# Moving two loop starts by one place, and the transposes of the values to the place beside the Gelu

**Profile.** One profiled execution on the slowest core, in us unless ns is written; L12 is line 12 of the kernel. 1 busy time (PEld: TensorE's weight loads), 2 busy tenths in 40 slices (PEclk: granted clock), 3 DMA queues, 4 the chain that ended last, 5 costly groups with the idle time before them and its releaser, 6 DMA issues.

```text
span 4933.6 us, 70260 instructions
## 1 busy us (share of the span) xinstructions
PE 4135.6 (84%) x17522; PEld 1484.2 (30%) x17522; DVE 3823.1 (77%) x4863; ACT 3729.7 (76%) x6655; POOL 2382.7 (48%) x3621
## 2 busy tenths in 40 slices
PE   3798788888888888888888888888888888888887
PEld 1233222332233233223323322322332232233234
DVE  7895487878878887887888788788878878888733
ACT  1221398888888888888888888888888888888841
POOL 6300005436544743654564374456437445643764
PEclk9898799999999999999999999999999999999988
DMA  5324323112121211222112121211312121121135
GB/s 208 137 119 174 94 48 64 35 27 44 26 46 27 36 37 25 48 52 43 30 31 39 27 46 27 39 35 28 70 27 46 27 36 37 24 46 27 21 146 200
DMA packets 128905, 283.43 MB, mean 57 GB/s; under 512 B 31089, under 2 KB 37745, under 8 KB 121713
## 3 DMA queue, kind: packets, MB, share of 16 engines
q1 hardware_dynamic: 128624, 280.95, 23.8%
HBM read 189.76 MB, written 91.10 MB: 57 GB/s over the span
## 4 chain that ended last, share of the span: by engine, by line
PE 31%; issue 21%; ACT 13%; DVE 12%; POOL 9%; ACTq 1%; DMA 1%; DVEq 1%; POOLq 0%; SPq 0%
PE bank L1506 7%; PE pv_ps L1538 7%; ACT max_ps L1223 7%; PE max_ps L1553 5%; ACT prob L1213 5%; PE s_ps L1524 5%; DVE neg_max L1293 4%; PE bank L1488 3%; POOL z L1116 3%; POOL z L1064 2%; DVE att L1331 2%; POOL tmp L1064 2%; PE bank L1480 1%; PE bank L1457 1%; POOL hid L1064 1%
## 5 line engine op out<-in xcount | busy, mean ns | idle before, releaser
L1293 DVE TENSOR_REDUCE neg_max<-max_ps 128x1 f32<-128x1024 f32 x1536 | 1866.3, 1218 | 467.2 <-PE max_ps L1553 452.3
L1213 ACT ACTIVATE prob<-s_ps 128x512 f32<-128x512 f32 x3072 | 1764.5, 623 | 466.4 <-PE s_ps L1524 457.1
L1223 ACT ACTIVATE max_ps<-max_ps,neg_max 128x1024 f32<-128x1024 f32 x1536 | 1710.0, 1113 | 123.6 <-DVE neg_max L1293 121.4
L1524 PE MATMUL s_ps<-q_st,k_st 99*128 99x512 bf16 x3072 | 1175.4, 392 | 88.0 <-ACT prob L1213 61.9
L1553 PE MATMUL max_ps<-k_st,q_st 96*128 96x512 bf16 x3072 | 952.9, 392 | 324.3 <-ACT max_ps L1223 299.9
L1538 PE MATMUL pv_ps<-prob,v_t 128*32 128x512 f32 x6144 | 851.7, 628 | 1.0 <-ACT prob L1213 1.0
L1116 POOL TENSOR_TENSOR z<-tmp 128x256 f32<-128x256 f32 x144 | 100.8, 728 | 1429.1 <-DVE tmp L1391 1427.2
L1524 PEld LDWEIGHTS s_ps<-q_st,k_st 99*128 99x128 bf16 x3072 | 298.9, 97 | 1137.1 <-ACT prob L1213 864.6
L1064 POOL TENSOR_TENSOR tmp<-hid 128x512 f32<-128x512 f32 (+1 forms) x288 | 336.6, 1225 | 599.1 <-ACT hid L1198 584.7
L1331 DVE SCALAR_TENSOR_TENSOR att<-v,w_pe,att 128x496 f32<-128x496 f32 (+3 forms) x768 | 588.7, 767 | 0.1
L1506 PE MATMUL bank<-z,w_fc 128*128 128x256 f32 (+3 forms) x2304 | 516.7, 359 | 46.5 <-DVE v L1359 24.7
(11 more groups left out here) (131 smaller groups left out, 3845.5 us busy)
## 6 DMA issues: line engine op xcount, KB each, us to landing
parts_scratch<-parts SPq DMA_DIRECT2D x48, 768.0 KB, 4.3
q_st<-parts_scratch SPq DMA_DIRECT2D x288, 128.0 KB, 6.8
k_st<-parts_scratch SPq DMA_DIRECT2D x288, 128.0 KB, 7.3
xa<-in_x SPq DMA_DIRECT2D x32, 1024.0 KB, 7.6
norm<-inv_scratch SPq DMA_DIRECT2D x384, 64.0 KB, 2.0
x_scratch<-xa SPq DMA_DIRECT2D x16, 1024.0 KB, 4.1
x<-x_scratch SPq DMA_DIRECT2D x12, 1024.0 KB, 5.6
fc_freq_scratch<-fc_f SPq DMA_DIRECT2D x3, 3072.0 KB, 9.8
```

Source lines behind the costliest of these rows:

```text
L1213: nc.scalar.activation(prob[c % 2][:, h, :], s_ps[i % 2][:], ACT.Exp).then_inc(prob_ready, 1)
L1223: nc.scalar.activation(max_ps[unit % 2][:], max_ps[unit % 2][:], ACT.Exp, bias=neg_max[:, odd, unit:unit + 1], accum_out=row_sum[:, odd, u ...
L1293: nc.vector.tensor_reduce(neg_max[:, odd, unit:unit + 1], max_ps[unit % 2][:], op=ALU.max, axis=AX.X, negate=True).then_inc(max_ready, 1)
L1524: nc.tensor.matmul(s_ps[i % 2][:], k_st[u][0:KS, h, P * m:P * m + P], q_st[u][0:KS, h, HALF * hf:HALF * hf + HALF], start=True, stop=True) ...
```

**Starting point.**

| | us |
|---|---|
| time, median of 3 runs (lowest, highest) | 4941.92 (4934.11, 4947.36) |
| the profiled execution's own time | 4935.37 |
| its span | 4933.6 |
| busy TensorE (matmul) | 4135.6 (84%) |
| busy VectorE | 3823.1 (77%) |
| busy ScalarE | 3729.7 (76%) |
| busy GpSimd | 2382.7 (48%) |
| chain that ended last: TensorE, issue, ScalarE, VectorE, GpSimd | 31%, 21%, 13%, 12%, 9% |
| mean granted clock of TensorE | 0.956 |

**Reference program.**

```python
def attention(x, qkv_w, proj_w, pe_w):           # 4 heads, keys of 16, values of 32
    qkv = conv1x1(x, qkv_w).reshape(b, NUM_HEADS, 2 * KEY_DIM + HEAD_DIM, n)
    q, k, v = jnp.split(qkv, [KEY_DIM, 2 * KEY_DIM], axis=2)
    attn = softmax(einsum('bhdn,bhdm->bhnm', q, k) * SCALE, axis=-1)
    out = einsum('bhdj,bhij->bhdi', v, attn).reshape(b, c, h, w)
    out = out + dwconv3x3(v.reshape(b, c, h, w), pe_w)
    return conv1x1(out, proj_w)

def fmffn(x, fc1_w, fc1_b, cw, fc2_w, fc2_b):
    t = gelu(einsum('bhwc,oc->bhwo', x_channels_last, fc1_w) + fc1_b, approximate=False)
    f = rfft2(windows_4x4(t), norm='ortho') * complex(cw)
    t = irfft2(f, s=(4, 4), norm='ortho')
    return einsum('bhwo,co->bhwc', t, fc2_w) + fc2_b

y = silu(conv1x1(x, cv1_w)); a, bf = y[:, :C], y[:, C:]
for i in range(3):
    bf = bf + attention(bf, qkv_w[i], proj_w[i], pe_w[i])
    bf = bf + fmffn(bf, fc1_w[i], fc1_b[i], cw[i], fc2_w[i], fc2_b[i])
return silu(conv1x1(concatenate([a, bf], axis=1), cv2_w))
```

**Patch.** Three lists of places are edited. ScalarE's loop starts in front of place 30 of the odd step, not 31, and VectorE's in front of 51, not 52. In even steps both transpose jobs stand at place 51 (chunk 12, head 3), not at 52 and 54; TensorE's job and VectorE's read-out both move. The jobs of the odd steps stay, among them the last piece of the second layer's product at place 51.

```diff
-ACT_TURN, DVE_TURN = 31, 52
+ACT_TURN, DVE_TURN = 30, 51
...
 V_AT = [[(12, 2), (12, 2)], [(12, 2), (13, 2)]]
-V_T_AT = [[(13, 0), (13, 2)], [(15, 0), (15, 2)]]
+V_T_AT = [[(12, 3), (12, 3)], [(15, 0), (15, 2)]]
```

**Estimate beforehand.** In the image steps no engine is full for long; ScalarE, VectorE and TensorE hold each other up through shared buffers. Terms of 38, 33 and 4 us take 75 off 4942: 4867 us, 8 in 10 between 4835 and 4905.

**After the run.** New time over old: 0.9763, so faster.

| | before | after |
|---|---|---|
| time, median of 4 runs (lowest, highest), us | 4940.51 (4934.11, 4947.36) | 4823.33 (4820.08, 4827.00) |
| ratio to before, 95% interval | | 0.9763 (0.9746 to 0.9780) |
| the profiled execution's own time, its span, us | 4935.37, 4933.6 | 4820.08, 4818.3 |
| busy TensorE, VectorE, ScalarE, us | 4135.6, 3823.1, 3729.7 | 4081.1, 3807.7, 3717.1 |
| mean granted clock of TensorE | 0.956 | 0.970 |

A forecast was written before the change was run, and what follows sets the result against it.

The forecast's parts named there:

- The transposes run inside the wait, and the second one leaves its place behind the values: Even step, TensorE's 2.15 us wait for `prob` during the Gelu: transposes run inside it; 1.6 us in 24 steps, 38 us.
- The turn of VectorE's loop is hidden: Odd step: the 2.62 us loop turn, put ahead of the 5.76 us bank wait, is hidden; 1.6 us in 21 turns, 33 us.
- ScalarE's turn: Odd step: 1.07 us before ScalarE's exponential is its loop turn; TensorE lost only 0.19 us; 0.2 us a turn, 4 us.
- GpSimd has long idle times, so it should follow: GpSimd, running the Fourier stages, has long idle times and should follow the other engines; no time of its own counted.
- The strongest way to the other side: Even steps: place 52's scores a microsecond late in 24 steps, loop turns not shortened: 4965 us; slower by over 0.3%: 0.02.

**Why the time came out lower than predicted.**

The direction was right and the size was not: 75 us forecast, 117 measured, 4823 us where 4835 to 4905 had been given.

**The main cause.** Two things made most of the gain. VectorE's loop turn, hidden in the wait for the bank, is worth 2.33 us in each of 21 turns, 49 us. And TensorE's granted clock falls to 1.2 GHz less often behind its stands, the stretches in which it runs nothing: 22 falls behind the even step's Gelu in 22 pairs of steps became 6, and 14 in the first half of the even step became 1. By the same places with and without one, a fall cost 2.15 us at the first and 1.65 us at the second, which makes an estimate of 34 and 21 us. Without any transposes moved, VectorE's loop start and eight transposes that nobody reads gave 0.9746 of the time before, against 0.9763 for the whole change.

**The step that failed** was to end the sum at the edited places and to give the clock no term. A pair of steps became 5.29 us shorter: 2.33 at VectorE's loop start, 1.88 behind the even Gelu, 1.99 in the first half of the even step, where nothing was edited and the forecast had nothing, less 0.91 given back elsewhere. Over 22 pairs the 1.99 us are 44.

**The transposes run inside the wait, and the second one leaves its place behind the values: 1.6 us.** The term was near in size, 1.88 us a pair, which is luck, as its reason was wrong. Eight unread transposes in the wait, with the real ones left in their places, made the kernel as fast as moving them: 4889 against 4888 us. Where no fall happens the two differ by 0.28 us. The forecast had seen that the product with the values took 1.93 us behind the wait and 1.06 elsewhere, but gave this no term of its own. That a product takes nearly double with the same operands was here the clock at half (granted clock 0.50 in that stretch), and it should have been priced as such, for every product in the stretch: four transposes took 1.06 us in it and 0.60 behind it.

**The turn of VectorE's loop is hidden: 1.6 us in each of 21 turns.** Right in mechanism, and too small. The turn took 2.33 us out of places 118 to 123 of a pair, around the loop start: by medians, the exponential behind the reduction comes 1.77 us sooner, and one three places on another 0.60, where ScalarE had waited 0.45 us for scores. The forecast left the second out. And what the turn does goes on behind it. With this loop start moved alone, the first half of the next even step, where nothing was edited, was 1.93 us shorter. VectorE's cast there took 0.72 us, not 1.33, TensorE's stand was 1.12 us, not 1.92, and the fall of the clock behind it did not come in 21 of 22 pairs. A projection made twice in front of that stand, which shortens it to 1.03 us, brought the falls from 14 to 2 and took 15 us off the kernel by itself. Of the 1.93 us, 1.41 lie in the stretch around the stand (places 7 to 16), where a fall costs 1.65 us and the slower splits of queries and keys 0.77; the rest is spread, and no run says what it comes from. About 0.5 us is given back before place 50.

**ScalarE's turn: 0.2 us, 4 us in all.** Nothing: with that loop start moved alone the ratio was 1.0004 (0.9994 to 1.0013). The reason given for so small a term, that TensorE is busy there, fits. The time to the exponential of place 31 lost 1.28 us, and those to places 30 and 34 took 0.55 and 0.69 back. The turn does not fit whole into the wait of 1.67 us in front of place 30.

**GpSimd has long idle times, so it should follow.** It follows, but it isn't neutral: when the other engines move against it, other VectorE operations fall beside its own. VectorE's casts waited for it: in eight traces, 437 of them began while a GpSimd operation had more than 0.15 us still to run, and each ended 0.28 to 0.29 us behind the end of that operation.

**The strongest way to the other side**, late scores with TensorE still slow, did not come: the scores of place 52 began 1.07 us behind the first exponential after the Gelu, against 0.65 before, and ScalarE did not wait for them.

The Trainium skill, TensorE: Matmul & The Clock Gate, section "HAM oscillation — how this bites in real kernels", says that waits between bursts of products can put TensorE to half its clock, so that each next burst starts slow. The trace agrees: beside the Gelu of the kernel before, the granted clock was 1.00 until 0.4 us before the end of the stand, and then 0.50 for 6.8 us. The page's case has longer waits, for DMAs; here stands of 2.15 and 1.92 us were followed by the slow clock.

**What to carry to other kernels.**

Where TensorE's products take longer behind a wait than elsewhere, price the clock first, from equal products at either level: here it mattered less which work filled the wait than that something did, and one product made twice was worth more than it cost. Count the slow stretches in every round, too, as an edit can thin them out or bring them up at places that it does not touch. Put a loop's turn in front of a wait that is longer than the turn; a shorter wait only moves it. And when one engine shifts by 2 us a round, look a whole round ahead for what its operations then fall beside.

**What the runs showed of the hardware.**

The turn of VectorE's loop, seen from the engine, was 2.62 us of idle time, and vanished whole in a wait of 5.76 us. ScalarE's showed as 1.07 us, yet did not fit whole into a wait of 1.67 us: the idle time that shows of a turn need not be all of it. A cast over 128x512 elements took 0.42 us with GpSimd idle and up to 1.35 us beside it, with the same operands, and ended 0.28 to 0.29 us behind the GpSimd operation that it had met.

A fall of the granted clock lasted 3.4 or 6.8 us in the steps, and cost 2.15 us of the kernel's time behind the Gelu and 1.65 us in the first half of the even step. Whether one came was not settled by the stand alone: over eight traces a fall came behind 38 of 59 stands of 1.9 us at the same place, and in no pair of the 117 where it was at most 1.5 us; in three pairs of the kernel before the same stand of 1.9 us was followed by none. Behind the Gelu, with the longest stand cut from 2.15 to 1.15 us, falls still came in 4 to 6 of 22 pairs. With one stand filled, more falls came elsewhere (from 4 to 9 and to 11 at places 118 to 124, behind VectorE's loop start in the odd step). What decides this was not tried.
